# Attention over windows: where TensorE waits, and where the exponential stands in ScalarE's queue

### Which function is being tuned?

```python
# x: 1024 tokens of 64 channels, 8 images, 8 heads, a window of 32 keys behind each token
q  = (x  @ Wq.T).reshape(b, t, h, e) / scale
kk = (xp @ Wk.T).reshape(b, tp, h, e) / scale
v  = (xp @ Wv.T).reshape(b, tp, h, e)
kw, vw = kk[:, idx], v[:, idx]               # idx: t + (0..31)
dot  = jnp.einsum('bthe,btkhe->bthk', q, kw)
attn = jax.nn.softmax(dot, axis=-1)
out  = jnp.einsum('bthk,btkhe->bthe', attn, vw)
return out.reshape(b, t, h * e) @ Wu.T + bu
```

### What does the change do?

TensorE's gathered waits are taken apart. Each of the four (values of image 0, queries, scores, values of image 1) stands ahead of the products that need it, and an increment of a new semaphore that nobody waits for follows each, so that the wait stands on this increment. The two places inside the transposes and the projection carry no wait any more. On ScalarE the exponential, which was last in the turn of block b (for block b+3), comes one place later in the queue: in the next turn, behind the copy of the values of image 0. On VectorE the sums move from the end of one turn to the beginning of the next, which leaves the order of its instructions as it was; the prologue has one exponential and one sum less.

```diff
-TURN_AHEAD, KEYS_AHEAD, SCORES_AHEAD, QUERIES_AHEAD = 1, 2, 3, 4
+TURN_AHEAD, KEYS_AHEAD, EXP_AHEAD, SCORES_AHEAD, QUERIES_AHEAD = 1, 2, 2, 3, 4
...
 def attention_pe(nc, pe, m, at):
+    def passed():
+
+        pe.sem_inc(at.passed, 1)
+
...
-    def turn_probs(i, b, image, carry=None):
+    def turn_probs(i, b, image):
...
-                if carry is not None and k == 3:
-                    carry()
...
-    def before_products(i, b):
-
-        if exists(i, b + QUERIES_AHEAD):
-            before_queries(i, b + QUERIES_AHEAD)
-        if exists(i, b + SCORES_AHEAD):
-            before_scores(i, b + SCORES_AHEAD)
-        before_values(i, b, 1)
-
     def project_values(i, b):
...
-                if (h, image) == (H4 - 1, 1) and exists(i, b + 1):
-                    before_values(i, b + 1, 0)
...
     def body(i):
         for b in range(BODY):
+            before_values(i, b, 0)
+            passed()
             values(b, 0)
             if exists(i, b + TURN_AHEAD):
-                turn_probs(i, b + TURN_AHEAD, 0, lambda: before_products(i, b))
-            else:
-                before_products(i, b)
+                turn_probs(i, b + TURN_AHEAD, 0)
             if exists(i, b + QUERIES_AHEAD):
+                before_queries(i, b + QUERIES_AHEAD)
+                passed()
                 queries(b + QUERIES_AHEAD)
             if exists(i, b + SCORES_AHEAD):
+                before_scores(i, b + SCORES_AHEAD)
+                passed()
                 scores(b + SCORES_AHEAD)
+            before_values(i, b, 1)
+            passed()
             values(b, 1)
...
-    before_values(0, 0, 0)
...
 # attention_act
     def body(i):
         for b in range(BODY):
             values(i, b, 0)
+            if exists(i, b + EXP_AHEAD):
+                exponentials(i, b + EXP_AHEAD)
...
                 probs(i, b + TURN_AHEAD, 1)
-            if exists(i, b + SCORES_AHEAD):
-                exponentials(i, b + SCORES_AHEAD)
...
-    exponentials(0, 2)
...
 # attention_dve
     def body(i):
         for b in range(BODY):
+            if exists(i, b + EXP_AHEAD):
+                sums(i, b + EXP_AHEAD)
             if exists(i, b + SCORES_AHEAD):
                 less_max(i, b + SCORES_AHEAD)
...
             join(i, b)
-            if exists(i, b + SCORES_AHEAD):
-                sums(i, b + SCORES_AHEAD)
...
-    sums(0, 2)
```

More of the change, by code:

```diff
@@ L1518, in program @@
         at.g_ready = sem("at_g_ready")
+        at.passed = sem("at_passed")
         at.xw_in_psum = sem("at_xw_in_psum")
```

### What did one profiled run look like?

One profiled execution on the slowest core, in us unless ns is written; L12 is line 12 of the kernel. 1 busy time (PEld: TensorE's weight loads), 2 busy tenths in 40 slices (PEclk: granted clock), 3 DMA queues, 4 the chain that ended last, 5 costly groups with the idle time before them and its releaser, 6 DMA issues.

```text
span 714.3 us, 31801 instructions
## 1 busy us (share of the span) xinstructions
PE 541.4 (76%) x14586; PEld 401.8 (56%) x14586; DVE 461.9 (65%) x554; ACT 366.1 (51%) x558; POOL 292.2 (41%) x275
## 2 busy tenths in 40 slices
PE   6668878877876787878876577888888888884556
PEld 1147666665532566556655555667667667663343
DVE  0579977887305898877882826676676666656544
ACT  0265665665312656565552335666666666663522
POOL 4046756666200555655561234434344344321400
PEclk8958978998788579898899758999999999998769
DMA  8320000000003100000000720000000000000002
GB/s 308 73 48 4 4 4 4 4 4 3 5 4 67 37 3 4 4 4 4 4 4 20 154 103 4 4 0 0 0 0 0 0 0 0 0 2 1 0 2 118
DMA packets 6398, 17.90 MB, mean 25 GB/s; under 512 B 1869, under 2 KB 4237, under 8 KB 5573
## 3 DMA queue, kind: packets, MB, share of 16 engines
q1 hardware_dynamic: 6286, 16.24, 8.2%
HBM read 12.37 MB, written 3.87 MB: 23 GB/s over the span
## 4 chain that ended last, share of the span: by engine, by line
PE 48%; DVE 24%; ACT 12%; issue 9%; DMA 4%; POOL 2%; SPq 1%; ACTq 0%; DVEq 0%; POOLq 0%
PE banks L301 13%; PE banks L234 9%; PE banks L859 5%; DVE y L357 5%; PE banks L888 4%; DVE stats L1069 4%; DVE y L1071 4%; ACT hy L390 3%; DVE y L334 3%; ACT hy L1030 3%; PE banks L650 3%; PE banks L915 2%; DMA off<-in_places_dram 2%; DVE hy L431 2%; PE banks L934 2%
## 5 line engine op out<-in xcount | busy, mean ns | idle before, releaser
L357 POOL TENSOR_TENSOR y<-hy,hx 128x576 f32<-128x576 f32 (+1 forms) x92 | 166.9, 1831 | 181.6 <-DVE hy L431 179.1
L301 PE MATMUL banks<-y,xt 32*64 32x144 f32 (+1 forms) x5888 | 148.6, 327 | 52.1 <-DVE y L334 40.3
L301 PEld LDWEIGHTS banks<-y,xt 32*64 32x64 f32 x5888 | 127.5, 152 | 69.5 <-issue 50.6
L357 DVE TENSOR_TENSOR y<-hy,hx 128x576 f32<-128x576 f32 (+1 forms) x92 | 113.2, 1268 | 5.1 <-PE banks L301 0.5
L1147 POOL TENSOR_TENSOR y<-y,stats 128x1024 f32<-128x1024 f32 x32 | 60.9, 1902 | 105.4 <-DVE stats L1079 105.3
L384 ACT ACTIVATE hx<-banks 128x576 f32<-128x576 f32 x100 | 65.0, 654 | 67.1 <-PE banks L186 63.9
L234 PE MATMUL banks<-y,w_dc 64*64 64x256 f32 x1152 | 76.7, 421 | 4.1 <-DVE y L334 2.3
L390 ACT ACTIVATE hy<-banks 128x768 f32<-128x768 f32 (+1 forms) x92 | 70.3, 813 | 13.7 <-PE banks L204 13.2
L334 DVE COPY y<-banks 128x768 f32<-128x768 f32 x50 | 47.6, 951 | 45.0 <-PE banks L301 44.8
L1069 DVE TENSOR_REDUCE stats<-banks 128x16 f32<-128x1024 f32 x32 | 39.2, 1224 | 55.4 <-PE banks L888 55.3
L915 PE MATMUL banks<-identity,y 128*128 128x128 f32 x256 | 49.3, 297 | 30.2 <-ACT hy L1030 26.9
(11 more groups left out here) (141 smaller groups left out, 841.5 us busy)
## 6 DMA issues: line engine op xcount, KB each, us to landing
src<-in_x_dram SPq DMA_DIRECT2D x4, 578.0 KB, 5.6
y<-in_w_dram SPq DMA_DIRECT2D x1, 2080.0 KB
xt<-in_xt_dram SPq DMA_DIRECT2D x1, 2048.0 KB, 11.3
off<-in_w_dram SPq DMA_DIRECT2D x2, 1024.0 KB
out_dram<-tokens SPq DMA_DIRECT2D x4, 512.0 KB, 2.6
offsets_dram<-tokens SPq DMA_DIRECT2D x32, 54.0 KB
off<-offsets_dram SPq DMA_DIRECT2D x16, 108.0 KB
w_dc<-in_w_dc_dram SPq DMA_DIRECT2D x2, 288.0 KB, 8.8
```

The source lines that it names most:

```text
L301: last = nc.tensor.matmul(ap(out, [[UNIT_ROWS * PITCH - 2, 3], [PITCH, strip.n], [1, WIN_COLS]]), m.xt[32 * j:32 * j + 32, strip.tile_row, ...
L357: multiply(dst, hy, hx, ALU.mult).then_inc(cv.s_ready[g], 1)
```

### How long did it take before?

| | |
|---|---|
| time, median of 3 | 715.19 us |
| the profiled execution | 716.14 us, span 714.3 us |
| TensorE busy | 541.4 us (76%) |
| VectorE busy | 461.9 us (65%) |
| ScalarE busy | 366.1 us (51%) |
| GpSimd busy | 292.2 us (41%) |
| attention, 505 to 530 us of the span | TensorE 21.34 of 25.00 us busy, granted clock 1.00 |
| VectorE, maximum (L1069) and sums (L1077), 32 each | 1224 and 1217 ns each |
| VectorE, reciprocal (L1079) | 0.25 us each |
| TensorE, fourth transpose and others (L915), 256 | 49.3 us busy, 30.2 us idle before them |

### Did it help?

Change in run time: -4.6%.

| | before | after |
|---|---|---|
| time, median of 10 | 718.36 us (714.32 to 726.93) | 685.37 us (680.33 to 695.4) |
| ratio after to before | | 0.9537, 95% interval 0.9491 to 0.9584 |
| span of the profiled execution | 714.3 us | 685.8 us |
| attention: from the first maximum of a score block to the next stage's first reduction | 425.58 to 648.87: 223.3 us | 426.88 to 619.24: 192.4 us |
| one turn in its steady part | 6.74 us | 5.64 us |

The kernel is faster by 4.6%. Ratios here are of undisturbed runs alone, so they can differ a little from the quotient of two medians. In the two profiled executions the attention accounts for the whole difference: it is 30.9 us shorter, while the stages ahead of it and behind it are some 1 us longer each.

A forecast was written before the change was run, and what follows sets the result against it. TensorE's own 5.82 us was to bound each attention turn; with 0.1 to 0.3 us for increments, about 6.05 us. Saving 0.7 us in about 29 turns (20 us), plus perhaps 1 us of prologue, took 715.2 to about 695 us, range 687 to 706.

The forecast's parts named there:

- The cause that it named: Attention: TensorE stands 0.92 us at each turn's fourth transpose until the first values' copy is done, which transpose and queries don't need.
- The change takes both causes away: Attention: the copy no longer stands behind the 1.06 us exponential, and TensorE asks for it only ahead of the second values.
- The turn's own work: Attention: without the 0.92 us wait, TensorE's own work of 5.82 us sets the turn, which was 6.74 us.
- Four increments a turn: TensorE's queue in attention: four added increments with waits cost an estimated 0.1 to 0.3 us per turn together.
- The shorter prologue: Attention's prologue: with an exponential less ahead of its copies, it may give 1 us more.
- The strongest way to the other side: TensorE runs empty at each increment, 0.3 us each, 1.2 us a turn; kernel about 724 us; chance of slower 0.06.
- the softmax ring: Attention: exponential, sums, reciprocal, maximum and subtraction, together 5.0 us plus about 0.3 us handing over, stay under TensorE's work.
- A scaled block: Attention: a scaled block should still arrive some half a microsecond before its transposes.

### Why was the prediction right in direction and too small in size?

The prediction gave 695 us with a range of 687 to 706 us; the kernel took 685.37 us, below the range. The cause that it named is the cause. Two terms of its sum for the turn, which gave 6.05 us where 5.64 were measured, had the wrong size.

**What caused the gain: right.** The prediction said that TensorE stood at the fourth transpose of each turn until ScalarE's copy of the first values was done, although neither the transpose nor the queries and scores behind it need that copy. This is the main cause, and it is all of it: with that one wait moved to the second values, and everything else as before, a turn of the attention took 5.64 us in place of 6.74, exactly as with the whole change, and the kernel 680.51 us beside 715.13 for the kernel before (ratio 0.9445, interval 0.9369 to 0.9522).

**"The change takes both causes away": only one of the two was needed.** The prediction counted the copy's place behind the exponential as a cause beside the gathered waits. They are two ways of easing the same wait, and they don't add. With TensorE's waits taken apart and the exponential left where it was, a turn takes 5.64 us and the kernel 685.62 us; with the exponential moved and the waits left gathered, 6.19 us and 703.39 us, as TensorE still halts for the early copy. Once the wait is late, the old order leaves 1.34 us between the copy's end and its use. The move makes that 1.89 us, which gains no time, and shortens the room between GpSimd's scaling and the transposes from 1.20 to 0.37 us.

**The turn's own work, 6.74 - 0.92 = 5.82 us: mis-sized by 0.18 us.** The prediction took the idle time of 0.92 us for the whole price of the halt. Measured on the transposes, the halt cost more. The first two lines are of the kernel before, the last is of the kernel after:

```profile
541.11 0.55 PE L915 MATMUL banks<-identity,y 128*128 128x128 f32 x3
...
542.57 0.30 PE L915 MATMUL banks<-identity,y 128*128 128x128 f32 x1 [0.92 <-ACT hy L1030]
...
538.20 0.66 PE L917 MATMUL banks<-identity,y 128*128 128x128 f32 x4
```

Before, the four took 1.76 us from the first one's start to the fourth one's end (541.11 to 542.87 us), after, 0.66 us. That is 1.10 us, the whole difference between the turns. From the first transpose's start to the start of the queries behind the group it is 1.69 us (to 542.80) and 0.59 us (to 538.79), the same difference. Beside the idle time of 0.92 us there are 0.18 us because the fourth transpose stands apart: three and one take 0.55 and 0.30 us, four in a row 0.66 us. A shorter halt had the same addition: with the exponential moved and the waits left gathered, 0.32 us of idle made the four 0.51 us longer (1.17 us), 0.19 us beyond the idle. The Trainium skill, "TensorE: Matmul & The Clock Gate", section "Step-by-step: what each phase is for", says that an isolated matmul cannot hide the time in which its results drain, while in a stream this overlaps with the next; the trace agrees, with 0.30 us for the transpose alone and 0.66 us for four. Over 28 steps 0.18 us make 5 us.

**Four increments a turn at 0.1 to 0.3 us together: mis-sized, they cost nothing that can be seen.** The turn is 5.64 us with four, as with one, and TensorE's chain has no gap at them. The price had been read from 0.17 us of idle weight loading ahead of a transpose with fulfilled waits. That time is not the price of a wait. In the kernel before (first line) it also stands ahead of the first values, which have no wait of their own there; in the kernel after (second line) it is missing ahead of the second values, which have a wait and an increment:

```profile
540.51 0.43 PEld L934 LDWEIGHTS banks<-hy 64*64 64x64 f32 x16 [0.17 <-issue]
...
535.17 0.43 PEld L936 LDWEIGHTS banks<-hy 64*64 64x64 f32 x16
```

Nor does it cost time where matmuls cover it, as in the steady turns after the change, where TensorE was busy for 25.00 of 25.00 us. The term of about 0.23 us over 28 steps makes 6.4 us.

**The sum with both terms put right.** A turn of 6.05 us was forecast, 5.64 measured, and 0.41 us in 28 steps are 11.5 us; 695 less that is 683.5, beside the measured 685.37. The shorter prologue, put at 1 us, gave less: from the first maximum to the fourth it is 18.44 us before and 18.12 us after.

**The strongest way to the other side, an emptied pipeline at each increment, 0.3 us each and a kernel of 724 us:** it did not happen with one increment at a place, but gaps of this kind exist. With four increments at each place, twelve more a turn, TensorE showed idle time ahead of the second values (0.23 us), and a turn took 6.26 us.

**What would bound the turn next: right.** TensorE's own work was to set it, and the softmax ring over ScalarE and VectorE to stay under it. TensorE is now busy for 25.00 of 25.00 us in the middle of the attention, at the granted clock of 1.00 as before. The ring was put at 5.0 us and 0.3 for handing over; from the exponential's start (533.19 us) to the end of the next subtraction (538.12 us) it takes 4.93 us, and the next exponential, behind the copy, starts at 538.88. A scaled block was to arrive half a microsecond ahead of its transposes and arrives 0.37 us ahead.

Not tried: the waits taken apart but standing on the products themselves, without increments. What the increments are worth against that stays open.

### What carries over to other kernels?

A wait belongs ahead of the first instruction that needs it: an in-order engine that asks early for something it uses late makes its own queue a part of that something's path. When a chain of waits closes into a ring over several engines, look for the link that no data needs and cut that one first; here reordering the engine that is waited for brought nothing more. And price a halt of TensorE by the stretch from the start of the group that it splits to the group's end, compared with the same group in a row, not by the idle time alone. Idle weight loading that matmuls cover is no price at all.

### What did the runs show of the hardware that was not expected?

- A halt cost TensorE more than its idle time, by about the same amount for a long and a short one: 0.92 us of idle lengthened a group of four transposes by 1.10 us, 0.32 us of idle by 0.51 us.
- An increment of a semaphore on TensorE's queue was free where one stood ahead of a group of products (four a turn: 0.00 us against one a turn), and cost 52 ns each on average where four stood in a row (0.62 us for twelve more). Why the first is free and the further ones are not, no run here shows.
